# Two cross-attentions and two feed-forwards: another order of the fillers, a third bank, and normalising on GpSimd

**Profiler page.** One profiled execution on the slowest core, in us unless ns is written; L12 is line 12 of the kernel. 1 busy time (PEld: TensorE's weight loads), 2 busy tenths in 40 slices (PEclk: granted clock), 3 DMA queues, 4 the chain that ended last, 5 costly groups with the idle time before them and its releaser, 6 DMA issues. The chain is left out here.

```text
span 2501.7 us, 35649 instructions
## 1 busy us (share of the span) xinstructions
PE 1988.6 (79%) x13832; PEld 1119.9 (45%) x13832; DVE 1680.6 (67%) x2624; ACT 1008.4 (40%) x1514; POOL 583.8 (23%) x520
## 2 busy tenths in 40 slices
PE   2699989989975799999999478888873567777786
PEld 2365655556643344444444255555552223333332
DVE  6566666666556644444443677777766799999997
ACT  2233333333324433323333233433435756666672
POOL 0122122221110011110100011111110355556562
PEclk9999999999996799999999789999997889999997
DMA  7000000000101100000000300000000000000000
GB/s 272 1 1 1 1 1 1 1 1 1 68 1 70 43 0 0 0 0 0 0 0 1 119 1 1 1 1 1 1 1 34 1 1 17 17 17 17 17 17 34
DMA packets 22261, 47.76 MB, mean 19 GB/s; under 512 B 4465, under 2 KB 4593, under 8 KB 20721
## 3 DMA queue, kind: packets, MB, share of 16 engines
q1 hardware_dynamic: 22144, 46.10, 5.0%
HBM read 37.71 MB, written 8.39 MB: 18 GB/s over the span
## 5 line engine op out<-in xcount | busy, mean ns | idle before, releaser
L604 PE MATMUL psum<-w_mem,work_mem 128*128 128x512 f16 x1152 | 285.1, 406 | 64.9 <-DVE work_mem L745 61.0
L792 POOL TENSOR_TENSOR work_mem<-work_mem 128x616 f32<-128x616 f32 x128 | 155.8, 1217 | 759.5 <-DVE work_mem L698 759.5
L666 ACT ACTIVATE work_mem<-psum 77x1024 f16<-77x1024 f32 x128 | 130.6, 1020 | 380.7 <-PE psum L572 380.7
L522 PE MATMUL psum<-work_mem,w_mem 128*128 128x512 f16 x1152 | 263.1, 379 | 9.9 <-DVE work_mem L730 8.2
L1481 PE MATMUL psum<-work_mem,w_mem 128*128 128x512 f16 x1024 | 252.2, 398 | 7.0 <-DVE work_mem L1647 5.7
L1126 PE MATMUL psum<-w_mem,work_mem 128*128 128x512 f16 x1024 | 232.0, 389 | 17.1 <-DVE work_mem L1187 17.1
L1112 PE MATMUL psum<-work_mem,w_mem 128*128 128x512 f16 x1024 | 241.9, 379 | 0.0
L1469 PE MATMUL psum<-w_mem 128*128 128x512 f16 x512 | 139.7, 399 | 110.0 <-DVE w_mem L1617 97.8
L703 DVE TENSOR_TENSOR work_mem<-psum,work_mem 77x1024 f16<-77x1024 f32 x128 | 155.8, 1217 | 86.7 <-ACT work_mem L666 86.2
L604 PEld LDWEIGHTS psum<-w_mem,work_mem 128*128 128x128 f16 x1152 | 115.5, 103 | 215.7 <-DVE work_mem L745 70.1
L1711 POOL TENSOR_TENSOR work_mem<-work_mem 128x512 f32<-128x512 f32 x120 | 165.1, 1401 | 120.0 <-DVE work_mem L1610 120.0
(11 more groups left out here) (231 smaller groups left out, 3620.9 us busy)
## 6 DMA issues: line engine op xcount, KB each, us to landing
x_sb<-in_x SPq DMA_DIRECT2D x8, 1024.0 KB, 14.3
out_x<-x_sb SPq DMA_DIRECT2D x8, 1024.0 KB, 4.3
w_mem<-in_w_fc SPq DMA_DIRECT2D x1, 4096.0 KB, 14.7
work_mem<-in_w_proj SPq DMA_DIRECT2D x1, 4096.0 KB, 12.7
work_mem<-in_w2T SPq DMA_DIRECT2D x4, 1024.0 KB, 10.4
work_mem<-in_L_wkv SPq DMA_DIRECT2D x1, 3072.0 KB, 14.0
w_mem<-in_w1T SPq DMA_DIRECT2D x3, 1024.0 KB, 6.9
work_mem<-in_L_wq SPq DMA_DIRECT2D x1, 2048.0 KB, 7.6
```

The costliest lines, as they stand in the source:

```text
L522: last = pe.matmul(psum[:, bank(p), :], wq[:, wi, k, j * P:(j + 1) * P], xT[:, xi, k, :], start=(n == 0), stop=(n == 3 * KC - 1))
L604: last = pe.matmul(psum[:, bank(p), :], oT[:, t % 2, oi, c, :], wo[:, wi, c, :], start=(n == 0), stop=(n == 3 * OC - 1))
L666: act.activation(eT[0:NKEY, g0 % 2, 0].rearrange("p h n -> p (h n)"), psum[0:NKEY, 2:4, :].rearrange("p a n -> p (a n)"), ACT.Copy).then_i ...
L792: pool.tensor_tensor(e[:, g0 % 2], e[:, g0 % 2], mx[:, g0 % 2].unsqueeze(2).to_broadcast([P, 8, NKEY]), ALU.subtract).then_inc(less, 1)
```

**Starting point.**

| what | us |
|---|---|
| median of 3 runs | 2506.23 |
| the profiled execution's time | 2503.45 |
| its span | 2501.7 |
| PE busy in the span | 1988.6 (79%) |
| DVE busy | 1680.6 (67%) |
| ACT busy | 1008.4 (40%) |
| POOL busy | 583.8 (23%) |
| first attention, 650 us from 95 to 745 us: PE, DVE, POOL busy | 580.75, 409.77, 139.11 |
| second attention, 455 us from 1440 to 1895 us: PE, DVE, POOL busy | 378.98, 334.86, 85.15 |

**Computes.**

```python
def _L1_xattn_ref(x, context, context_mask, Wq, Wk, Wv, Wo):
    B, N, _ = x.shape
    M = context.shape[1]
    hd = DIM // HEADS
    scale = hd ** (-0.5)
    q = (x @ Wq).reshape(B, N, HEADS, hd).transpose(0, 2, 1, 3)
    k = (context @ Wk).reshape(B, M, HEADS, hd).transpose(0, 2, 1, 3)
    v = (context @ Wv).reshape(B, M, HEADS, hd).transpose(0, 2, 1, 3)
    scores = jnp.einsum('bhid,bhjd->bhij', q, k) * scale
    scores = jnp.where(context_mask[:, None, None, :], scores, max_neg)
    attn = jax.nn.softmax(scores, axis=-1)
    out = jnp.einsum('bhij,bhjd->bhid', attn, v)
    out = out.transpose(0, 2, 1, 3).reshape(B, N, DIM)
    return out @ Wo
...
x = x + _L0_xattn_ref(_layernorm(x, axis=-1), ctx_768, ..., mask_1x1xSxS2_bk0)
x = x + _L0_ffn_ref(_layernorm(x, axis=-1), ...)
x = x + _L1_xattn_ref(_layernorm(x, axis=-1), ctx_768, mask_BxS2_bf1, L1_xattn_Wq, ...)
x = x + _L1_ffn_ref(_layernorm(x, axis=-1), ...)
```

**Patch.** In the second attention the value product of 8 heads goes to one bank instead of two, the fillers use three banks (5 to 7) instead of two, and they stand in other slots: the first tile of x goes to slot 7 of the turn before, k0 to slot 7, v0 to slot 3. In both attentions GpSimd, not VectorE, normalises x, one tile of 128 rows at a time, and it waits for the turn that frees the tile's buffer. The statistics of the second attention move from slot 3 to slot 1.

```diff
@@ fillers of the second attention
-                before_t = {0: ["x0"], 1: ["wo"], 2: ["q0"], 3: ["wo"], 4: ["q2"], 5: ["wo"], 6: ["q3"], 7: ["wo"]}
-                after_t = {0: ["o", "x1"], 1: ["x3"], 2: ["o"], 3: ["q1"], 4: ["o"], 6: ["o"]}
-                after_pv = {0: ["x2"], 1: ["k0"], 2: ["v0"]}
+                before_t = {0: ["x1"], 1: ["wo"], 2: ["q0"], 3: ["wo"], 4: ["q1"], 5: ["wo"], 6: ["q3"], 7: ["wo"]}
+                after_t = {0: ["o", "x2"], 1: ["x3"], 2: ["o"], 3: ["v0"], 4: ["o"], 5: ["q2"], 6: ["o"], 7: ["k0"]}
+                after_pv = {7: ["X0"]}
...
+                        elif name == "X0":
+                            if 0 <= it + 2 < NSEQ:
+                                made.append(("x", it + 2, 0))
...
-            turns = range(-1, NSEQ + 1)
+            turns = range(-1 if L == 0 else -2, NSEQ + 1)
+            RING = 2 if L == 0 else 3
...
             def bank(p):
-                return 6 + item[p] % 2
+                return 8 - RING + item[p] % RING
+
+            def wait_tile_free(eng, b, t):
+
+                if t >= 2:
+                    eng.wait_ge(f_full, item["x", b, t - 2] + 1)
+                elif b > 0:
+                    eng.wait_ge(f_full, item["x", b - 1, t + 2] + 1)
...
                 def room(p):
-                    at_least(pe, f_free, item[p] - 1)
+                    at_least(pe, f_free, item[p] - RING + 1)
...
-                            last = pe.matmul(psum[:, 4 + h // 4, (h % 4) * OW:(h % 4 + 1) * OW],
+                            to = psum[:, 4 + h // 4, (h % 4) * OW:(h % 4 + 1) * OW] if L == 0 else \
+                                psum[:, 4, h * OW:(h + 1) * OW]
+                            last = pe.matmul(to,
...
@@ VectorE
-                    if kind == "x" and i < NT - 2:
-                        norm.normalise(dve, b, i + 2)
...
-                norm.normalise(dve, 0, 0)
-                norm.normalise(dve, 0, 1)
...
-                        if n == 3 and it + 2 < NSEQ:
-                            if L == 0 and it == -1:
+                        if L == 0 and n == 3 and it + 2 < NSEQ:
+                            if it == -1:
                                 dve.wait_ge(x_in, 16 * (NSEQ - 1))
+                            norm.wait_tiles(dve, it + 1)
                             norm.statistics(dve, it + 2)
-                        if n in (6, 7) and it + 2 < NSEQ:
-                            norm.normalise(dve, it + 2, n - 6)
+                        if L == 1 and n == 1 and 1 <= it + 2 < NSEQ:
+                            norm.wait_tiles(dve, it + 1)
+                            norm.statistics(dve, it + 2)
...
@@ GpSimd
+                def tile(b, t):
+                    wait_tile_free(pool, b, t)
+                    norm.normalise(pool, b, t)
+
                 norm.rstds(pool, 0)
+                for t in range(NT):
+                    tile(0, t)
                 norm.rstds(pool, 1)
+                for t in range(2 if L == 0 else NT):
+                    if L == 0 or t < 3:
+                        tile(1, t)
+                if L == 1:
+                    tile(1, 3)
...
+                        if L == 0 and n in (0, 1) and it + 1 < NSEQ:
+                            tile(it + 1, n + 2)
-                        if n == 3 and it + 2 < NSEQ:
+                        if n == (3 if L == 0 else 2) and it + 2 < NSEQ:
                             norm.rstds(pool, it + 2)
+                        if n in ((6, 7) if L == 0 else (4, 5)) and it + 2 < NSEQ:
+                            tile(it + 2, n - (6 if L == 0 else 4))
+                        if L == 1 and n in (0, 1) and 2 <= it + 1 < NSEQ:
+                            tile(it + 1, n + 2)
```

More of the change, by code:

```diff
@@ L404, in normalise, with wait_tiles @@
                                   self.rstd[:, t:t + 1], ALU.subtract, ALU.mult).then_inc(self.xn_done, 1)
+            def wait_tiles(self, eng, b):
+                eng.wait_ge(self.xn_done, START + (b + self.seqs + 1) * NT)
+                eng.wait_ge(self.mv_done, START + (b + self.seqs + 1) * NT)
             def wait_normalised(self, eng, b, t):
@@ L709, in divide @@
                     g0 = U0 + b * NU + u
-                    ov = psum[:, 4:6, 0:4 * OW].rearrange("p a (h x) -> p a h x", x=OW)
+                    if L == 0:
+                        ov = psum[:, 4:6, 0:4 * OW].rearrange("p a (h x) -> p a h x", x=OW)
+                    else:
+                        ov = psum[:, 4, 0:8 * OW].rearrange("p (a h x) -> p a h x", a=2, x=OW)
                     rv = rinv[:, g0 % 2].rearrange("p (a h) -> p a h", a=2)
```

**Predicted.** TensorE was taken to bound the first attention, VectorE the second. 2.5 + 3 + 3 - 2.7 - 2.4 = 3.4 us a turn, 24 us over seven turns, about 5 us back: 2525 us, 2490 to 2550 us 8 times in 10.

**Effect.** Change in run time: +1.6%.

The changed kernel takes 2546.02 us (median of 4 runs, 2545.18 to 2547.85) against 2505.95 us for the kernel before (median of 4): a ratio of 1.0163, 95% interval 1.0145 to 1.0181, so 40 us slower. The span of the profiled execution grew from 2501.7 to 2545.0 us, by 43.3 us.

| stretch (us) | before | after | difference |
|---|---|---|---|
| to the last projection of the first attention | 759.7 | 766.2 | +6.5 |
| from there to the last product of the first feed-forward | 623.5 | 623.3 | -0.2 |
| from there to the first scores of the second attention | 55.5 | 61.9 | +6.4 |
| from there to its last projection | 469.6 | 500.1 | +30.5 |
| the rest | 593.4 | 593.5 | +0.1 |

The account below looks back on a forecast made before the run.

Parts of the forecast that it names:

- three banks: Second attention: the third bank removes most of the 18.8 us that turns of x wait for a bank, about 2.7 us a turn.
- new order of fillers and statistics: Second attention: new waits of 2.5 us a turn before the scores and about 3 us more before the projection.
- GpSimd normalising, second attention: About 3 us a turn of waits for the third and fourth tiles of x, against about 2.4 us given back by VectorE.
- GpSimd normalising, first attention: First attention, where TensorE is busy nearly all the time: about 5 us back.
- waits for GpSimd's tiles: Second attention, each turn: some 2 us for the third tile of x and about 1 us for the fourth.
- VectorE's relief: Second attention: 17.1 us of normalising leaves VectorE, and the less loaded engine gives back about 2.4 us a turn.
- The tile: Normalising one tile of x on GpSimd, behind the subtraction: 1.0 us, by the subtraction's rate for 512 columns.
- The clock: Named beside VectorE's 2.4 us as standing against the added waits; no size given.
- The starts: First attention as a whole gives about 5 us back; no term for the start of either attention.
- the key product right before the scores: Second attention, slot 7: its split parts take 3.6 us with about 1.1 us between, a new wait of 2.5 us a turn.
- the projection, which lost the value product in front of it: Second attention, slot 2: without the value product and with statistics a slot ahead, about 3 us more wait for transposed input.

**Why the forecast had the direction right and half of the size.**

The changed kernel took 40 us more; 19 us more were forecast. The main cause is normalising on GpSimd, above all in the second attention: with VectorE normalising there, and all else as changed, the kernel took 2514.6 us, 30 us less; with VectorE in the first attention alone 2538.0 us, 6.5 us less. (Differences are taken against the kernel before in the same comparison, 2502.8 to 2506.3 us.) These are the parts of the change, each measured as the difference of two kernels that differ in it (the banks against the kernel before, the order on top of the banks, GpSimd against the whole change; forecast terms: per turn, times seven):

| part | forecast us | measured us |
|---|---|---|
| three banks | -18.9 | -17.5 |
| new order of fillers and statistics | +38.5 | +21.8 |
| GpSimd normalising, second attention | +4.2 | +29.8 |
| GpSimd normalising, first attention | -5 | +6.5 |
| sum | +18.8 | +40.6 (whole change: 40.1) |

- **The step that failed is the price of GpSimd in the second attention, +4 us for what measured +29.8.** The forecast set 3 us a turn of waits for GpSimd's tiles against 2.4 us a turn that a relieved VectorE would give back, and counted the clock as a further help. The waits came as priced: in each of six turns 2.2 us for the third tile and 1.1 us for the fourth, 19.7 us in all. The relief did not come, and the clock fell.
- **VectorE's relief was worth nothing that the runs show.** With two GpSimd instructions moved so that no turn waits for a tile, VectorE was busy for 326.3 us from the first scores to the last projection, against 341.0 us with VectorE normalising. TensorE's waits for it were the same (projections 47.1 against 46.8 us, query products 10.4 against 10.3), and the kernel took 2520.4 us, 7.3 us more than with VectorE normalising.
- **The tile was priced from a neighbour.** It was estimated at 1.0 us, by the rate of GpSimd's subtraction of two tensors (1.22 us for 616 columns); the trace shows 2.08 us, against 0.54 us on VectorE while GpSimd did nothing and 1.06 us beside GpSimd's subtraction. That the waits came out as priced all the same is luck: the work of TensorE beside the chain took 2.6 us at the border shown, not about 2. The Trainium skill (GPSIMD Engine Reference, Engine selection) puts operations with one input on GpSimd roughly at line rate; here the measured tile took 3.8 times VectorE's 0.54 us, and the measurement decides.
- **The place matters more than the rate.** With the tile moved ahead of the subtraction in GpSimd's order, at the same 2.08 us, 22.5 of the 29.8 us come back. Behind the subtraction the tile is in one chain with scores, two VectorE passes and subtraction, 6.9 us from the scores to the turn of x.
- **The clock was put on the wrong side.** With VectorE normalising in the second attention the granted clock from the first scores to the last projection was 0.94, with GpSimd 0.90, and TensorE was busy 19.5 us longer with the same matmuls (against the kernel before, at 0.93, it was 13.3 us). But it is an effect more than a cause: with added matmuls in the two waits it stayed at 0.95, the stretch took 490.2 us in place of 500.1, and the kernel 2541.0 us, 3.4 us less.
- **The starts were left out or had the wrong sign.** The first attention was to give 5 us, for which the forecast had no row, and took 6.5: a single wait of 4.81 us for a tile behind subtraction and bias on GpSimd, and a start about 3 us later. The second attention's first scores came 6.4 us later behind the first attention, and nothing in the sum stood for that; with VectorE normalising there it was 2.7 us.
- **The banks came out right, in part by luck.** The turns of x waited 18.8 us for a bank; three banks alone took 2485.2 us, 17.5 us less. These waits went, but the trace has 10 us more of waits for tiles and 4.5 us more of the projections in their place.
- **The order was put too high, and its loss in the wrong part.** It was priced at 2.5 us a turn for the key product right before the scores, and 3 us for the projection, which lost the value product in front of it and has the statistics one slot earlier. Without GpSimd the order costs 21.8 us, not 38.5. The scores' wait is there (25.1 us in all), but moving the key product back gave nothing (2545.1 us), or cost 14 us where VectorE normalised: its split then stood right before the statistics on VectorE, and scores and projection waited for both. Moving the statistics back to slot 3 cost 15 us. What the order lost is the place of v0, q1 and q2: back at their old places they give 18.2 us back, though the scores wait as long as before; the projection's wait shows only 8 of them. So a wait seen in the trace was not worth its length.

That the direction held owes something to two errors that met: the order 17 us too high, GpSimd 37 us too low. With the order at its measured 21.8 us the same sum would have come to +2 us. How the 18.2 us divide between v0 and the two queries was not tried; nor how much of the 21.8 us comes from VectorE making the first two tiles two slots earlier than in the kernel before.

**What to carry to other kernels.**

An engine that is busy a fifth of the time can still be the wrong place for a step: ask which instruction stands before it in that engine's order and what that one waits for, and price the step from a row of the same operation on the same engine, not from a neighbour. Taking work off an engine was worth nothing by itself here: ask which wait for that engine gets shorter. Here the third bank helped the turns that waited for a bank, and taking apart the lump of statistics in front of the longest waits for data gave a further 11 us (2477.9 us). Before a wait is priced as a gain, look for the next wait that the same chain or queue will put in its place.

**What the runs showed of the hardware that was not expected.**

GpSimd took 2.08 us (2066 to 2105 ns over 64 tiles) to subtract one per-row value from 512 fp32 columns and multiply by another, 4.1 ns a column; its subtraction of two tensors took 1.22 us for 616 columns, 2.0 ns a column.

VectorE's time for the same tile went with what GpSimd did. In the kernel before, 12 of its 96 such instructions took 1.06 us, and these are the ones that ran beside a GpSimd instruction; the other 84 took 0.54 us. Two of them, and the GpSimd instruction beside the first, in the timeline of 1605 to 1619 us:

```profile
1613.87 1.22 POOL L792 TENSOR_TENSOR work_mem<-work_mem 128x616 f32<-128x616 f32 x1 [4.79 <-DVE work_mem L698]
1614.30 1.06 DVE L403 TENSOR_SCALAR work_mem<-x_sb,work_mem 128x512 f32<-128x512 f32 x1
...
1617.64 0.54 DVE L403 TENSOR_SCALAR work_mem<-x_sb,work_mem 128x512 f32<-128x512 f32 x1
```

TensorE's projection of 12 matmuls took 2.75 us at a granted clock of 1.00, 4.30 us at 0.64 and 5.30 us at 0.50. The last two came after waits of 2.80 and 3.22 us; matmuls of no use put into those waits kept the one that took 4.30 us at 2.75 us.
